# First two graph-attention layers: one-hot rows by comparison on VectorE instead of turning on TensorE and casting on ScalarE

**Profiler page.** One profiled execution on the slowest core, in us unless ns is written; L12 is line 12 of the kernel. 1 busy time (PEld: TensorE's weight loads), 2 busy tenths in 40 slices (PEclk: granted clock), 3 DMA queues, 4 the chain that ended last, 5 costly groups with the idle time before them and its releaser, 6 DMA issues. The chain is left out here.

```text
span 2108.4 us, 43229 instructions
## 1 busy us (share of the span) xinstructions
PE 1653.0 (78%) x9241; PEld 1053.5 (50%) x9241; DVE 1582.2 (75%) x4409; ACT 1353.4 (64%) x5000; POOL 1506.9 (71%) x1649
## 2 busy tenths in 40 slices
PE   7377778778886668777778776679999999999984
PEld 5244445555554435444445444445565555555552
DVE  4567777777778556666666667878999998999987
ACT  3267667666765544544545546547888888888876
POOL 3667777777776677777777773666888777777763
PEclk9578888787778777888887888879999999999985
DMA  7655555554640454455444641344544444444421
GB/s 191 174 141 141 146 141 139 143 145 138 206 128 27 121 136 128 135 136 137 137 130 135 199 122 41 100 123 109 141 135 129 133 134 127 130 134 135 131 69 61
DMA packets 130635, 274.39 MB, mean 130 GB/s; under 512 B 39700, under 2 KB 65273, under 8 KB 130366
## 3 DMA queue, kind: packets, MB, share of 16 engines
q0 software_dynamic: 64128, 181.33, 32.2%
q1 hardware_dynamic: 61564, 86.45, 13.7%
q10 hardware_dynamic: 4699, 3.86, 0.7%
HBM read 255.00 MB, written 17.20 MB: 129 GB/s over the span
## 5 line engine op out<-in xcount | busy, mean ns | idle before, releaser
L1256 POOL DMA_INDIRECT rows<-table,index_all x1320 | 1285.2, 974 | 474.8 <-issue 363.1
L1744 PE MATMUL bank<-rows,onehot 128*128 128x264 f32 (+1 forms) x2640 | 971.6, 480 | 135.6 <-ACT rows L1467 78.0
L1467 ACT ACTIVATE rows<-rows,wgt 128x33 f32<-128x33 f32 (+2 forms) x3120 | 809.7, 344 | 1.2 <-issue 1.1
L836 DVE TENSOR_TENSOR sums<-sums,bank 128x264 f32 (+1 forms) x1320 | 554.8, 420 | 247.4 <-PE bank L1744 138.3
L1744 PEld LDWEIGHTS bank<-rows,onehot 128*128 128x128 f32 x2640 | 502.7, 224 | 296.9 <-issue 138.7
L1419 ACT CAST onehot<-bank 128x768 f32<-128x768 bf16 x240 | 175.4, 739 | 127.7 <-PE bank L1665 125.5
L1475 ACT ACTIVATE prod<-bank 128x512 f32<-128x512 f32 x240 | 134.4, 560 | 126.8 <-PE bank L1756 121.3
L1763 PE MATMUL bank<-late,onehotT 128*128 x1320 | 199.1, 288 | 0.4 <-DVE prod L845 0.4
L1426 ACT COPY scoreT<-bank 44x256 f32<-44x256 f32 (+2 forms) x120 | 39.4, 329 | 229.9 <-PE bank L1695 198.0
L845 DVE TENSOR_TENSOR prod<-prod,bank 128x512 f32<-128x512 f32 x240 | 151.6, 632 | 14.6 <-PE bank L1763 9.2
L1665 PE MATMUL bank<-identb,onehotT 128*128 128x128 bf16 x1320 | 145.9, 260 | 15.9 <-DVE onehotT L713 11.1
(11 more groups left out here) (204 smaller groups left out, 1752.9 us busy)
## 6 DMA issues: line engine op xcount, KB each, us to landing
locb<-loc_d SPq DMA_DIRECT2D x120, 352.0 KB, 3.9
rows<-table,index_all POOLq DMA_INDIRECT x1320
flags<-flags_d SPq DMA_DIRECT2D x508, 27.5 KB
table<-rows SPq DMA_DIRECT2D x25, 136.0 KB, 1.8
table<-rows SPq DMA_DIRECT2D x25, 134.0 KB, 3.5
late<-table SPq DMA_DIRECT2D x1, 3300.0 KB, 16.5
table<-rows SPq DMA_DIRECT2D x25, 129.5 KB, 2.2
late<-table SPq DMA_DIRECT2D x1, 3212.5 KB, 15.5
```

The lines of the kernel that those rows point to most:

```text
L836: done(v.tensor_tensor(a, a, sum_bank(l, t, s)[:, 0:VV], ALU.add), "add")
L1256: g.indirect_dma_start(out=rows[:, t.u, s, 0:ROW[l]], out_offset=None, in_=table[l], in_offset=bass.IndirectOffsetOnAxis(ap=index_all[:, t ...
L1467: i = a.activation(r, r, ACT.Copy, scale=wgt[:, t.u, h * B + s:h * B + s + 1])
L1744: done(m.matmul(sum_bank(l, t, s)[:, 0:VV], onehot[:, t.u, s, :], rows[:, t.u, s, 0:VV], start=True, stop=True), "agg")
```

**Starting point.**

| what | value |
|---|---|
| profiled execution: its own time / its span | 2110.22 us / 2108.4 us |
| busy: TensorE, VectorE, ScalarE, GpSimd | 78%, 75%, 64%, 71% |
| mean granted TensorE clock | 0.844 of full speed |
| gathers L1256, GpSimd | 1320, 974 ns each, 1285.2 us |
| turning of tiles L1665, TensorE | 1320, 260 ns by the model |
| casts L1419, ScalarE | 240, 739 ns each |
| products L825, VectorE | 280, 430 ns each |
| products L1467, ScalarE | 3120, 344 ns each |

**Computes.**

```python
xW = (x @ W).reshape(n, heads, out_ch)
e = leaky_relu(alpha_s[src] + alpha_d[dst], 0.2)
m = segment_max(e, dst); w = exp(e - m[dst]); z = segment_sum(w, dst)
out = segment_sum(xW[src] * (w / z[dst])[:, :, None], dst).reshape(n, heads * out_ch) + bias
...
x = _layernorm(x + L0(x))      # L0: layer, elu, layer  -> layers 0 and 1 here
x = _layernorm(x + L1(x))      # one layer with 8 heads -> layer 2 here
```

**Change tried.**

`onehot` is no longer turned and cast in layers 0 and 1. The local destination numbers of all slots are turned once, before layer 0 (four TensorE transposes and a copy of 128 by 440), and VectorE then makes each tile's 128 by 128 matrix by comparing a row of column numbers with one number per partition, 11 comparisons a batch, one per slot of the batch before. Layer 2 keeps the old way. In layer 0 one product moves from VectorE to ScalarE: 8 and 3 a batch instead of 7 and 4. The fill of `attrT` with ones, which used the same memory, moves on GpSimd from the start of layer 1 to its end.

```diff
-OWNER = ("AVAAVAAVAAV", "VAAAAAAAAAA", "VAVAPAPAPAP")
+OWNER = ("AVAAVAAAVAA", "VAAAAAAAAAA", "VAVAPAPAPAP")
...
+        loc_all = part(10240, SLOTS, P)
...
             ch(v.tensor_copy(index_all[:, :], bank[7][:, 0:SLOTS]))
             mark("INDEX_DONE")
+            dve.wait_ge(p_pe, 23)
+            ch(v.tensor_copy(loc_all[:, :], bank[0][:, 0:SLOTS]))
...
+                def one_hot(t, s, l=l):
+
+                    kk = l * K + t.k
+                    if s == 0:
+                        need(dve, "agg", (kk - 2) * B)
+                    i = t.k * B + s
+                    done(v.tensor_scalar(onehot[:, t.u, s, :], iota[:, :], loc_all[:, i:i + 1], None, ALU.is_equal),
+                         "oneh")
...
+                        if l < 2 and left > 1:
+                            one_hot(n1, s)
...
                 if l < 2:
+                    for s in range(B):
+                        one_hot(t0, s)
                     for f in (scores, tops, tops2, links, finish_tops, mask):
...
-                if l == 1:
-
-                    pool.wait_ge(s_flag, 16 * 3)
-                    g.memset(attrT[:, :, :], 1.0).then_inc(p_pool, 1)
...
                     if l == 1 and i == NR - 1:
+                        need(pool, "oneh", 2 * K * B)
+                        g.memset(attrT[:, :, :], 1.0).then_inc(p_pool, 1)
...
-                        if left > 2 and s in AT[l]["hotT"]:
+                        if l == 2 and left > 2 and s in AT[l]["hotT"]:
                             hotT(n2, AT[l]["hotT"].index(s))
...
+                for c in range(4):
+                    m.transpose(bank[0][:, c * Q:(c + 1) * Q], loc_g[:, c, :], ident[0:Q, 0:Q]).then_inc(p_pe, 1)
...
-                    if s == 0:
-                        need(pe, "hotT", 2 * (l * K + t.k) + 2)
+                    if l < 2:
+                        need(pe, "oneh", i + 1)
+                    elif s == 0:
+                        need(pe, "hotT", 2 * t.k + 2)
...
-                        if s in AT[l]["hotP"]:
+                        if l == 2 and s in AT[l]["hotP"]:
                             hot(n2, AT[l]["hotP"].index(s))
```

More of the change, by code:

```diff
@@ L252, in gat_kernel @@
         ps_hot, ps_T, ps_e = bank[0], bank[1], bank[2]
-        ps_hotb = [[bank[i][:, :].bitcast(BF16) for i in two] for two in ((0, 7), (0, 7), (0, 0))]
+        ps_hotb = bank[0][:, :].bitcast(BF16)
         AD, WT, QT, FAC = 0, 264, 352, 440
@@ L266, in gat_kernel @@
         names = (
-            "hot hotp hotT "
+            "hot hotp hotT oneh "
             "ad sc1 sc2 sc3 sc "
@@ L306, in gat_kernel @@
         s_chain = sem("s_chain")
-        s_bias = sem("s_bias")
         p_pool, p_dve, p_pe = sem("p_pool"), sem("p_dve"), sem("p_pe")
@@ L407, in _ @@
             v = nc.vector
-            seeded(dve, "hot sc1 sc2 sc3 sc top0 topf top runl runr fresh rdrop seg1 seg diff mask "
+            seeded(dve, "hot oneh sc1 sc2 sc3 sc top0 topf top runl runr fresh rdrop seg1 seg diff mask "
                         "resc mulv add prod dot tad biased h3 selfq selfz selfr e5 e6 e7 e8 sum stat aggr rst shf norm")
@@ L527, in _ @@
             ch(v.tensor_copy(pidx[:, :], misc[:, 0:1]))
-            dve.wait_ge(p_pe, 20)
+            dve.wait_ge(p_pe, 24)
             ch(v.tensor_copy(pabT, ps_hot[0:8, 0:Q]))
@@ L707, in hot @@
                     kk = l * K + t.k
-                    need(dve, "hotp", 2 * (kk - 2))
                     need(dve, "ad", kk - 2)
                     if l == 2:
+                        need(dve, "hotp", 2 * (t.k - 2))
                         need(dve, "encp", (t.k - 2) * G)
@@ L859, in bias_add @@
                     if b == 0:
-                        dve.wait_ge(s_bias, 16 * 3)
+                        dve.wait_ge(s_w0, 16 * 4)
                         need(dve, "yTp", (1 if l == 0 else 3) * BLOCKS)
@@ L1000, in _ @@
                 if l:
-                    dve.wait_ge(p_pool, 26 if l == 1 else 27)
+                    dve.wait_ge(p_pool, 25 if l == 1 else 27)
                 load(t0)
@@ L1122, in first_metas @@
                     if l == 2:
-                        sp.wait_ge(p_pool, 25)
+                        sp.wait_ge(p_pool, 26)
                     for k in range(RING):
@@ L1416, in hotT @@
                     lo, hi = HOTS[g]
-                    need(act, "hotp", 2 * kk + g + 1)
+                    need(act, "hotp", 2 * t.k + g + 1)
                     need(act, "agg", (kk - 2) * B)
                     done(a.copy(onehot[:, t.u, lo:hi, :].rearrange("p s e -> p (s e)"),
-                                ps_hotb[l][g][:, 0:(hi - lo) * P]), "hotT")
+                                ps_hotb[:, 0:(hi - lo) * P]), "hotT")
                 def scores(t, l=l, H=H):
@@ L1521, in _ @@
                 if l < 2:
-                    for t in (t0, t1):
-                        for g in range(2):
-                            hotT(t, g)
                     for f in (scores, link, rescale, expw, weights):
@@ L1528, in _ @@
                         for i, b in enumerate((b1, b2, b3)):
-                            nc.scalar.dma_start(bias[:, i, :], b.partition_broadcast(P)).then_inc(s_bias, 16)
+                            nc.scalar.dma_start(bias[:, i, :], b.partition_broadcast(P)).then_inc(s_w0, 16)
                 else:
@@ L1661, in hot @@
                         need(pe, "hot", kk + 1)
-                    need(pe, "hotT", 2 * kk + g - (1 if l < 2 else 0))
+                    need(pe, "hotT", 2 * t.k + g)
                     lo, hi = HOTS[g]
                     for s in range(lo, hi):
-                        r = m.transpose(ps_hotb[l][g][:, (s - lo) * P:(s - lo + 1) * P], onehotT[:, t.u, s * P:(s + 1) * P],
+                        r = m.transpose(ps_hotb[:, (s - lo) * P:(s - lo + 1) * P], onehotT[:, t.u, s * P:(s + 1) * P],
                                         identb[:, :])
@@ L1813, in _ @@
                 if l < 2:
-                    for t in (t0, t1):
-                        for g in range(2):
-                            hot(t, g)
                     for t in (t0, t1, t2):
```

**Predicted.** GpSimd's back-to-back gathers were taken to bound layers 0 and 1. The terms 3.5 + 3.5 - 2 + 2 + 0.6 + 1 gave about 8.6 us, cut to 6 for waits: 2114 us, range 2099 to 2136.

**Effect.** Change in run time: +0.59%.

The change makes the kernel slower: 2116.77 us, the median of 13 runs (2109.54 to 2125.16), against 2104.46 us of the kernel before, run again beside it (13 runs, 2097.51 to 2112.03). The ratio is 1.0059, 95% interval 1.0041 to 1.0078, so 12.4 us, between 8.6 and 16.4.

A forecast was written before the change was run, and what follows sets the result against it.

The forecast's parts named there:

- the sum of 8.6 us: Whole kernel: added cost 3.5 + 3.5 - 2 + 2 + 0.6 + 1, about 8.6 us, before a discount for waits.
- the start: Ahead of layer 0: turning the destination numbers was to add 0.6 us.
- GpSimd bounds layers 0 and 1, so less work on TensorE and ScalarE buys almost nothing.: Layers 0 and 1: 440 back-to-back gathers take 550 us per layer; saved turning and casts lie off this path.
- A comparison takes about 0.2 us.: VectorE, layers 0 and 1: each of eleven new comparisons a batch was estimated at 0.2 us.
- The comparisons hold up the gathers that start while they run, 3 to 4 us in each of the two layers.: Layers 0 and 1: comparisons covering a gather's start cost 0.1 us on average; half of about 7 us per layer taken.
- Equal shares for both layers, and 2 us back in layer 0 for a product less on VectorE.: Gathers: 3.5 us lost in each of layers 0 and 1; the product taken off VectorE returns about 2 us in layer 0.
- The moved fill costs up to 1 us ahead of layer 2.: Before layer 2: the fill of attrT, moved there on GpSimd, costs up to 1 us.
- About 1 us at the end of each layer.: Last batches of layers 0 and 1, without gathers: added VectorE work delays the next layer by about 1 us each.
- 0.6 us for turning the destination numbers.: Ahead of layer 0: turning the destination numbers once adds 0.6 us.
- Some of 8.6 us hides in waits, hence 6.: Whole kernel: part of the summed 8.6 us was taken to hide in waits, leaving 6 us, 2114 us.

**Why the direction was right, and most terms of the sum were not.**

The forecast was 6 us slower (2114 us, likeliest case). The change cost 12.4 us (ratio 1.0059, interval 1.0041 to 1.0078). The main cause lies in layer 1, which GpSimd bounds: the 440 new comparisons there, 310 ns each, lengthened GpSimd's gathers from 955 to 973 ns on average, 7.9 us over 440 gathers. They did it mostly through other operations of VectorE. In 450 us of that layer 51 gathers instead of 17 began while a scan, a batch comparison, a difference or a product was running, and 44 of the 51 took over 1.0 us instead of 0.95. The second cause is a fill of 3.76 us that the change put on GpSimd's path into layer 2. What the change took off TensorE and ScalarE bought nothing that shows, as neither bounds these layers.

That the measured 2116.77 us came so near the forecast 2114 is in part luck: the kernel before, run again beside it, took 2104.46 us instead of the 2108.11 that the forecast started from, and in the sum of 8.6 us terms that were too high (the start, layer 0) stand beside terms that were far too low (layer 1, the fill).

Point by point:

- *GpSimd bounds layers 0 and 1, so less work on TensorE and ScalarE buys almost nothing.* Right. The gathers still follow each other at their own 0.30 us of issue, at 40 in 50 us, and waits for TensorE did not decide the pace in the changed kernel. The distance of layer 0 from its floor was misread, though: it was said to be some 10 us above 550 us, and it took 577.5 us from the first gather to the last. Its gathers took 988 ns on average, about 18 us more than undisturbed ones, and some 10 us were waits beyond the 0.30 us.
- *A comparison takes about 0.2 us.* Mis-sized: 305 ns on average, 279 at the median; those that began 0.5 to 0.8 us into a gather of layer 1 took 381. VectorE nevertheless stayed below the bound (175 of 200 us in layer 0), as forecast.
- *The comparisons hold up the gathers that start while they run, 3 to 4 us in each of the two layers.* This step failed in its mechanism and in its shares. Of 10.2 us of stretches in 780 to 1230 us of layer 1 only 1.5 lie at comparisons. With the column numbers that each comparison reads kept in PSUM, so that it reads no tensor from SBUF, layer 1 still took 559.9 us (552.9 before, 560.8 changed). With comparisons of one column, 200 ns each, it took 553.8 us. So in layer 1 it is the time that they take on VectorE which costs: they push the scan, the difference, the products and the batch comparison, which the kernel before had too, onto the starts of gathers that they used to miss (17 gathers in 450 us before, 51 after, 57 with PSUM, 11 with one column). Why the kernel before missed them so well (2.9 us of stretches) is open. With the comparisons behind the additions other operations met the gathers, yet the mean, 967 ns, came out near the 970 to 976 ns of four runs with full comparisons, so for layer 1 I cannot say how far their order and how far their amount sets the sum. The amount alone does not: in layer 0 VectorE's work grew as well and the gathers became shorter.
- *Equal shares for both layers, and 2 us back in layer 0 for a product less on VectorE.* The net of layer 0 was forecast at +1.5 us, and was -0.8 us (577.5 to 576.7, and 573.7 to 581.1 in the other runs with the comparisons), layer 1 was +7.9. Before, products made 5.8 of 12.8 us of stretches in layer 0; there the gathers that began while a scan, a batch comparison, a difference, a product or a bias addition was running fell from 80 to 50 in 450 us, and their mean from 988 to 981 ns. Why the same comparisons added such collisions in layer 1 and removed them here is open; the product moved away is part of it, as products stood at 8 of the 50 instead of 39 of the 80. The new owners alone, with turning and casts kept, lengthened layer 0 to 583.5 us in the one profile taken, and the whole kernel took a ratio of 1.0008 (0.9997 to 1.0019).
- *The moved fill costs up to 1 us ahead of layer 2.* This term was mis-sized most: with the fill placed between GpSimd's first two groups of blocks instead of behind the third, the stage took 92.2 us instead of 95.6 (90.3 before), so 3.4 us are the fill's. I had seen GpSimd wait 31 us for ScalarE in that stage and counted the fill as hidden; but those waits lie ahead of the place where the fill went, and the 17.2 us of waits behind it stayed 17.2 us. And it gave nothing back at its old place, where GpSimd waited 14.25 us for the table behind it and waits 17.73 us now.
- *About 1 us at the end of each layer.* Right behind layer 1 and not seen behind layer 0: GpSimd's first finished block came 18.3 us after the last gather of layer 1 instead of 17.1, and the stage behind layer 0 did not grow (79.7 to 79.4 us).
- *0.6 us for turning the destination numbers.* Not seen: the first gather came at 57.3 us instead of 59.2, and over the profiles of all eight kernels it came between 57.2 and 60.3 us, so a term of this size is below the scatter.
- *Some of 8.6 us hides in waits, hence 6.* Wrong: the sum without that discount was nearer. In layer 1 no gather waited longer than the 0.31 us of issue, so there was no wait for a stretched gather to hide in.

The Trainium skill, page "SBUF — State Buffer", section "Who interferes with whom", has VectorE and GpSimd share a pair of SBUF ports as an exclusive lock, taken by copies and tensor_scalar operations in the two-port modes and by operations with two SBUF inputs against a GpSimd operation that reads SBUF. This case's rows agree for the operations with two SBUF inputs (a gather of 1.24 us behind the start of the difference of scores, 1.15 behind that of a scan, 0.95 undisturbed) and for the batch comparison, if they began before the gather. The additions to `sums`, which read PSUM, stood 0.13 us after the start of 90 gathers of 353 and went with 0.44 us of stretches in all. By that rule alone the f32 comparisons of SBUF should have held gathers up as much. They did so rarely: 6 of the 30 gathers at whose start one was running with 0.15 us left took over 1.0 us, and all of them together account for 1.5 us. They were held up themselves, 381 ns instead of 279, where they began 0.5 to 0.8 us into a gather.

**What to carry to other kernels.**

Where one engine issues back to back, work moved to a neighbour is not free just because the neighbour stays below 90% busy, nor does it always cost: it cost 7.9 us in layer 1 and nothing in layer 0. Measure the mean duration of the bounding engine's own instruction, per stage, before and after. An experiment that lets the moved work keep its place and lose its length (one column instead of 128) shows that cost directly, and one that changes only what it reads shows whether its own operands matter. Waits in a stage hide an added instruction only if they lie behind it, and not all of those do; read which waits follow it and for what, not their sum.

**What the runs showed of the hardware that was not expected.**

- Whether a VectorE operation stretches a gather depends on which began first. Of 51 gathers of the changed kernel (780 to 1230 us) that began while a scan, product, difference or batch comparison had at least 0.15 us left to run, 44 took over 1.0 us; of 11 in whose first 0.13 us such an operation began, none did. A smaller number is stretched otherwise, as the gather of 1.16 us at 794.21 us, in which a batch comparison began 0.46 us after its start; why is open.
- The other way round, comparisons with their tensor in SBUF that began 0.5 to 0.8 us into a gather took 381 ns on average, the others 279. With the tensor in PSUM the two groups took 339 and 337 ns, with one column 201 and 200.
- A 128x128 f32 comparison takes 279 ns at the median with its tensor operand in SBUF, 339 ns with it in PSUM, and 200 ns on average with one column: 127 columns more cost 79 ns.
- The stage of layer 2, the same instructions in the profiles of all eight kernels, took 738.3 to 751.1 us. A single profile's total is no measure of a change of 12 us; its stages are.
